# x's pieces, batch 2's first half and the stores in another order in a kernel that generates its adapter weights

**Trace summary.** How to read it: one execution, slowest core, us unless ns; L and a number is a source line. 1 busy time by engine, 2 the same in 40 slices (tenths; PEclk the granted TensorE clock), 3 DMA queues, 4 the chain that set the end, 5 groups by cost and what they waited for, 6 DMA issues and landing times.

```text
span 207.9 us, 3169 instructions
## 1 busy us (share of the span) xinstructions
PE 174.4 (84%) x1290; PEld 105.6 (51%) x1290; DVE 154.6 (74%) x62; ACT 57.4 (28%) x103; POOL 74.1 (36%) x58
## 2 busy tenths in 40 slices
PE   1044498779797979989899998899999999998992
PEld 0010053424252425858586684567673765668970
DVE  2368997898999999934476495849999999984553
ACT  2000105111111111425254453264442454434000
POOL 2000000000000000445365883576758669698000
PEclk9998869999999999999999999999999999999999
DMA  6999999999999999999999999999999999999987
GB/s 215 426 419 432 419 438 419 432 426 432 426 432 426 432 422 403 418 437 429 418 426 430 433 411 416 440 432 426 429 422 432 419 435 411 405 386 376 362 300 286
DMA packets 15161, 85.12 MB, mean 409 GB/s; under 512 B 1062, under 2 KB 8235, under 8 KB 10284
## 3 DMA queue, kind: packets, MB, share of 16 engines
q1 hardware_dynamic: 15136, 84.94, 99.1%
q10 hardware_dynamic: 12, 0.00, 0.0%
HBM read 76.55 MB, written 8.39 MB: 409 GB/s over the span
## 4 chain that ended last, share of the span: by engine, by line
PE 54%; DMA 31%; DVE 11%; ACT 1%; issue 1%; SPq 0%; DVEq 0%
DMA w<-in_L_cond_Wdd_dram 24%; PE acc L580 18%; PE dn L694 14%; DVE w L336 11%; PE bank L718 10%; PE bank L683 7%; DMA w<-in_L_cond_Wdu_dram 7%; PE gt L594 1%; PE bank L624 1%; PE gt L597 1%; PE gt L610 1%; ACT g_rows L413 1%; ACT down L463 0%; DVE xs L388 0%; ACT xt L455 0%
## 5 line engine op out<-in xcount | busy, mean ns | idle before, releaser
L336 DVE STREAM_TRANSPOSE w<-w 128x4096 f32<-128x4096 f32 (+1 forms) x38 | 142.4, 3763 | 38.2 <-DMA w<-in_L_cond_Wdu_dram 24.7
L580 PE MATMUL acc<-w,st 128*32 128x512 f32 (+1 forms) x608 | 65.6, 559 | 22.8 <-DVE w L336 22.4
L528 POOL TENSOR_TENSOR xs<-xs,bu_all 128x1024 f32<-128x1024 f32 x16 | 37.8, 2368 | 103.0 <-PE bank L683 103.0
L580 PEld LDWEIGHTS acc<-w,st 128*32 128x32 f32 x608 | 16.5, 112 | 57.1 <-issue 33.6
L718 PE MATMUL bank<-wu_b,down 128*128 128x128 f32 (+2 forms) x224 | 32.1, 294 | 1.0 <-issue 0.6
L694 PE MATMUL dn<-xt,wd_b 128*128 128x256 f32 x128 | 30.8, 384 | 1.6 <-ACT down L463 0.9
L718 PEld LDWEIGHTS bank<-wu_b,down 128*128 128x128 f32 x224 | 27.6, 191 | 8.3 <-issue 5.8
L535 POOL TENSOR_TENSOR xs<-up_s,xs 128x512 f32<-128x512 f32 x20 | 25.4, 1283 | 10.2 <-ACT up_s L473 10.2
L694 PEld LDWEIGHTS dn<-xt,wd_b 128*128 128x128 f32 x128 | 23.0, 190 | 5.9 <-issue 2.3
L413 ACT ACTIVATE g_rows<-acc 128x512 f32<-128x512 f32 x16 | 9.6, 598 | 46.9 <-PE acc L580 46.9
L455 ACT ACTIVATE xt<-bank 128x512 f32<-128x512 f32 x32 | 17.3, 596 | 11.6 <-PE bank L683 11.6
(11 more groups left out here) (34 smaller groups left out, 41.0 us busy)
## 6 DMA issues: line engine op xcount, KB each, us to landing
w<-in_L_cond_Wdd_dram SPq DMA_DIRECT2D x15, 2048.0 KB, 13.1
w<-in_L_cond_Wdu_dram SPq DMA_DIRECT2D x15, 2048.0 KB, 20.9
xs<-in_x_dram SPq DMA_DIRECT2D x8, 1024.0 KB, 21.6
out_dram<-xs SPq DMA_DIRECT2D x7, 512.0 KB, 5.5
out_dram<-xs SPq DMA_DIRECT2D x3, 1024.0 KB, 20.0
w<-in_L_cond_Wdd_dram SPq DMA_DIRECT2D x4, 512.0 KB, 13.3
w<-in_L_cond_Wdu_dram SPq DMA_DIRECT2D x4, 512.0 KB, 16.8
out_dram<-xs SPq DMA_DIRECT2D x6, 256.0 KB, 3.0
```

The source lines that it names most:

```text
L336: nc.vector.transpose(part, part).then_inc(w_turned, 1)
L528: nc.gpsimd.tensor_tensor(xs[:, b, i0:i0 + UNIT_I], xs[:, b, i0:i0 + UNIT_I], bu_pair, ALU.add).then_inc(bu_added, 1)
L580: last = nc.tensor.matmul(a[TILE * place:TILE * (place + 1), k0 * SIDE:k1 * SIDE] .rearrange("p (k l) -> p k l", l=SIDE), st[:, r, low * T ...
```

**Starting point.**

| what | value |
|---|---|
| time, median of 3 (lowest, highest) | 209.38 us (209.37, 209.58) |
| the profiled execution's own time | 209.74 us |
| its span | 207.9 us |
| TensorE matmul busy | 174.4 us, 84% |
| VectorE busy | 154.6 us, 74% |
| ScalarE busy | 57.4 us, 28% |
| GpSimd busy | 74.1 us, 36% |
| read, written | 76.55 MB, 8.39 MB |
| mean rate over the span | 409 GB/s |

**Task.**

```python
B, L, D = x.shape              # 4, 1024, 512; BN = H = 128, all float32
dWd = ((cond @ Wdd.T + bdd) * 0.1).reshape(B, BN, D)     # Wdd: 65536 x 128, 32 MB
dWu = ((cond @ Wdu.T + bdu) * 0.1).reshape(B, D, BN)     # Wdu: 65536 x 128, 32 MB
down = relu(einsum('bld,bnd->bln', x, Wd + dWd) + bd)
up = einsum('bln,bdn->bld', down, Wu + dWu) + bu
return x + up
```

**Change tried.** Load order: x's piece 1 moves ahead of Wdd's last chunk, pieces 5 and 6 move one chunk forward, and piece 7 moves from ahead of Wdu's chunk 15 to ahead of chunk 8. The store of batch 2's first half of D is issued ahead of chunk 15, and thus waits there for its units. Batches 0 and 1 are stored by three quarters and one quarter of D, the first four rows of batch 3 over the whole of D. TensorE turns five units early, only unit 15 of the down projection remains behind the stream, and 21 up units are finished in the stream (20 before, the last of which ran after the last sums). The last group's addition is split into batch 0 and batches 1 to 3.

```diff
@@ -55,31 +55,31 @@
 EARLY = 3
 UNITS = [(b, i, 4, q * QD, QD) for q in range(2) for b in range(EARLY) for i in range(0, I, 4)]
 UNITS += [(3, i, 2, 0, HALF) for i in range(0, 4, 2)]
-UNITS += [(b, i, 4, 2 * QD, QD) for b in range(EARLY) for i in range(0, I, 4)]
+UNITS += [(b, i, 4, 2 * QD, QD) for b in range(EARLY) for i in range(0, I, 4)] + [(3, 0, 4, 2 * QD, QD)]
 UNITS += [(0, 0, 2, 3 * QD, QD), (0, 2, 2, 3 * QD, QD), (0, 4, 4, 3 * QD, QD)]
 UNITS += [(b, i, 4, 3 * QD, QD) for b in range(1, B - 1) for i in range(0, I, 4)]
-UNITS += [(3, 0, 4, 2 * QD, QD), (3, 0, 4, 3 * QD, QD)] + [(3, i, 1, 0, D) for i in range(4, I)]
+UNITS += [(3, 0, 4, 3 * QD, QD)] + [(3, i, 1, 0, D) for i in range(4, I)]
 UP_UNITS = len(UNITS)
 BANK_COLS = 2 * HALF
-POOL_UNITS = 20
+POOL_UNITS = 21
 UP_RING = 3
 
 
 
-EARLY_TURNS, EARLY_DOWNS = 4, 3
-TURN_AT = {0: 4, 1: 5, 2: 6, 3: 7, 4: 8, 5: 9, 8: 10, 9: 11, 10: 12, 12: 13, 28: 14}
-DOWN_AT = {0: 3, 1: 4, 2: 5, 3: 6, 4: 7, 5: 8, 7: 9, 8: 10, 10: 11, 11: 12, 14: 13}
+EARLY_TURNS, EARLY_DOWNS = 5, 3
+TURN_AT = {0: 5, 1: 6, 3: 7, 4: 8, 5: 9, 6: 10, 7: 11, 10: 12, 11: 13, 19: 14}
+DOWN_AT = {0: 3, 1: 4, 2: 5, 3: 6, 5: 7, 6: 8, 7: 9, 8: 10, 9: 11, 11: 12, 13: 13, 20: 14}
 assert list(TURN_AT.values()) == list(range(EARLY_TURNS, DOWN_UNITS - 1))
-LATE = (DOWN_UNITS - 2, DOWN_UNITS - 1)
-assert list(DOWN_AT.values()) == list(range(EARLY_DOWNS, LATE[0]))
-UP_COUNT = {9: 1, 11: 1, 12: 1, 13: 1, 14: 1, 15: 1, 17: 1, 18: 1, 19: 1, 20: 1, 21: 1, 22: 1, 23: 2,
-            25: 2, 26: 1, 27: 2}
+LATE = DOWN_UNITS - 1
+assert list(DOWN_AT.values()) == list(range(EARLY_DOWNS, LATE))
+UP_COUNT = {9: 1, 11: 1, 12: 1, 13: 1, 14: 1, 15: 1, 16: 1, 17: 1, 18: 1, 19: 1, 21: 2, 22: 1, 23: 1,
+            24: 1, 25: 2, 26: 1, 27: 2, 28: 1}
 UP_AT, UP_BEFORE_LAST = {}, 0
 for _t, _n in UP_COUNT.items():
     UP_AT[_t] = list(range(UP_BEFORE_LAST, UP_BEFORE_LAST + _n))
     UP_BEFORE_LAST += _n
-UP_BEFORE_DOWN = {LATE[0]: POOL_UNITS + 6, LATE[1]: POOL_UNITS + 8}
-assert UP_BEFORE_LAST == POOL_UNITS - 1
+UP_BEFORE_DOWN = POOL_UNITS + 9
+assert UP_BEFORE_LAST == POOL_UNITS
 
 
 BANK_USE = [("x", m) for m in range(2 * EARLY_TURNS)]
@@ -87,17 +87,17 @@
     if _t in TURN_AT:
         BANK_USE += [("x", 2 * TURN_AT[_t]), ("x", 2 * TURN_AT[_t] + 1)]
     BANK_USE += [("up", e) for e in UP_AT.get(_t, ())]
-BANK_USE += [("up", UP_BEFORE_LAST), ("x", 2 * LATE[1]), ("x", 2 * LATE[1] + 1)]
+BANK_USE += [("x", 2 * LATE), ("x", 2 * LATE + 1)]
 BANK_USE += [("up", e) for e in range(POOL_UNITS, UP_UNITS)]
 USE_OF = {use: k for k, use in enumerate(BANK_USE)}
 
-X_LOAD_AT = {0: 1, 2: 2, 4: 3, 6: 4, 10: 5, 12: 6, 30: 7}
-
-
-
-STORES = [(b, slice(0, I), slice(0, HALF)) for b in range(3)] + [(3, slice(0, 4), slice(0, HALF))]
-STORES += [(0, slice(i, i + 2), slice(HALF, D)) for i in range(0, 4, 2)] + [(0, slice(4, I), slice(HALF, D))]
-STORES += [(b, slice(i, i + 4), slice(HALF, D)) for b in range(1, 3) for i in range(0, I, 4)] + [(3, slice(0, 4), slice(HALF, D))]
+X_LOAD_AT = {2: 2, 4: 3, 6: 4, 8: 5, 10: 6, 16: 7}
+
+
+
+STORES = [(2, slice(0, I), slice(0, HALF))] + [(b, slice(0, I), slice(0, 3 * QD)) for b in range(2)]
+STORES += [(b, slice(i, i + 4), slice(3 * QD, D)) for b in range(2) for i in range(0, I, 4)]
+STORES += [(2, slice(i, i + 4), slice(HALF, D)) for i in range(0, I, 4)] + [(3, slice(0, 4), slice(0, D))]
 STORES += [(B - 1, slice(i, i + 1), slice(0, D)) for i in range(4, I)]
 
 
@@ -266,6 +266,7 @@
                     c = TURN_CHUNKS * it + u
                     if isinstance(it, int) and c == CHUNKS - 1:
                         load_x(0)
+                        load_x(1)
                         load_last(wdd_chunks[c], u, c - RING_D + 1, last_loaded_d)
                         continue
                     load_chunk(wdd_chunks[c], u, c - RING_D + 1 if later(c, RING_D) else None)
@@ -301,14 +302,16 @@
             for t in range(CHUNKS):
                 if 2 * t in X_LOAD_AT:
                     load_x(X_LOAD_AT[2 * t])
+                if t == CHUNKS - 1:
+                    store(*STORES[0])
                 summed = CHUNKS + t - RING_U + 1 if t >= RING_U else CHUNKS + t - RING_D + 1 if t < RING_D else None
                 if t < CHUNKS - 1:
                     load_chunk(wdu_chunks[t], slot_u(t), summed)
                 else:
                     load_last(wdu_chunks[t], slot_u(t), summed, last_loaded_u)
 
-            stores = 0
-            for b, rows, cols in STORES:
+            stores = 1
+            for b, rows, cols in STORES[1:]:
                 store(b, rows, cols)
                 stores += 1
             sp.wait_ge(out_stored, 16 * stores)
@@ -344,14 +347,18 @@
             def add_last_group():
 
                 g, d = 2 * GROUPS - 1, slice(D - D // GROUPS, D)
-                total = wu_b[:, :, d].rearrange("p b (s c) -> p c s b", c=C)
                 base = base_u[:, d].rearrange("p (s c) -> p c s", c=C)
                 parts = gt[:].rearrange("p c (s a b) -> p c s a b", s=SQ, b=B)
                 dve.wait_ge(g_turned, g + 1)
-                nc.vector.tensor_tensor(total, parts[:, :, :, 1], base.unsqueeze(3).to_broadcast([P, C, SQ, B]),
-                                        ALU.add).then_inc(part1_added, 1)
-                dve.wait_ge(part1_added, 1)
-                nc.vector.tensor_tensor(total, parts[:, :, :, 0], total, ALU.add).then_inc(last_added, 1)
+                for n, batches in enumerate((slice(0, 1), slice(1, B))):
+                    count = batches.stop - batches.start
+                    total = wu_b[:, batches, d].rearrange("p b (s c) -> p c s b", c=C)
+                    nc.vector.tensor_tensor(total, parts[:, :, :, 1, batches],
+                                            base.unsqueeze(3).to_broadcast([P, C, SQ, count]), ALU.add
+                                            ).then_inc(part1_added, 1)
+                    dve.wait_ge(part1_added, n + 1)
+                    nc.vector.tensor_tensor(total, parts[:, :, :, 0, batches], total, ALU.add
+                                            ).then_inc(last_added, 1)
 
             def turn(it):
                 for u in range(TURN_CHUNKS):
@@ -481,8 +488,8 @@
             store_group(GROUPS - 3)
             copy_group(GROUPS - 2, (GROUPS - 2) % 2)
             copy_x_unit(0)
+            store_group(GROUPS - 2)
             copy_x_unit(1)
-            store_group(GROUPS - 2)
             copy_group(GROUPS - 1, (GROUPS - 1) % 2)
             store_group(GROUPS - 1)
             copy_x_unit(2)
@@ -490,6 +497,7 @@
             copy_down(0)
             copy_x_unit(3)
             copy_down(1)
+            copy_x_unit(4)
             copy_down(2)
             for t in range(STEPS - 2):
                 if t % 4 == 2:
@@ -504,10 +512,8 @@
                 for e in UP_AT.get(t, ()):
                     copy_up(e)
             copy_group(2 * GROUPS - 1, 1)
-            copy_up(UP_BEFORE_LAST)
-            copy_x_unit(LATE[1])
-            for j in LATE:
-                copy_down(j)
+            copy_x_unit(LATE)
+            copy_down(LATE)
 
         @block.gpsimd
         def _(pool):
@@ -556,9 +562,7 @@
                     add_group(t // 4)
                 for e in UP_AT.get(t, ()):
                     finish_unit(e)
-            for e in range(UP_BEFORE_LAST, POOL_UNITS):
-                finish_unit(e)
-            add_bu(LATE[1])
+            add_bu(LATE)
 
         @block.tensor
         def _(pe):
@@ -629,11 +633,11 @@
                     if low == 0 and later(it, 1):
                         pe.wait_ge(g_ready, 2 * it + n - 1)
                     if isinstance(it, int) and c == CHUNKS - 1:
+                        turn_x_unit(1)
                         sum_last(CHUNKS, u, acc[n])
                         continue
                     if isinstance(it, int) and c == CHUNKS - 2:
                         turn_x_unit(0)
-                        turn_x_unit(1)
                         turn_down_group(GROUPS - 2, 0)
                     sum_chunk(c + 1, low, u, acc[n])
                     if u == 3 and is_first(it):
@@ -655,7 +659,7 @@
                             pe.wait_ge(base_d_summed, 1)
                         if not (isinstance(it, int) and it == TURNS - 1):
                             turn_down_group(2 * it, 0)
-                    if not is_first(it) and not (isinstance(it, int) and u == LOWS):
+                    if not is_first(it) and not (isinstance(it, int) and u):
                         keep_busy(1 if u % LOWS == 0 else 2)
 
             def wait_bank(kind, n):
@@ -708,8 +712,8 @@
                 b, rows, cols = unit_at(e)
                 if cols.stop > max([unit_at(before)[2].stop for before in range(e)], default=0):
                     pe.wait_ge(group_added, min(cols.stop * GROUPS // D, GROUPS - 1))
-                    if cols.stop == D:
-                        pe.wait_ge(last_added, 1)
+                if cols.stop == D:
+                    pe.wait_ge(last_added, 1 if b == 0 else 2)
```

(16 more changed lines are left out.)

**Outcome.** Run time went up by 0.81%.

The change made the kernel slower: 211.07 us median (209.97 to 212.71, six executions) against 209.38 us (209.15 to 209.58, six). The ratio is 1.0081, with a 95% interval of 1.0048 to 1.0113. Executions of the kernel before lie within 0.4 us of each other, those of the changed one within 2.7 us: 209.97 us at a mean granted clock of 0.986, and 210.88 to 212.71 us at 0.946 to 0.966. The profiled one took 211.81 us, with a span of 210.0 us, 2.1 us above that of before.

The account below looks back on a forecast made before the run. Transfers were taken to set the pace, with stores the second limit. TensorE ending 1.2 us sooner, less about 0.4 us lost at the stores, gave 0.8 us off 209.38: 208.6 us, between 207.6 and 210.0.

Parts of the forecast that it names:

- a gain of 0.8 us: Whole kernel: TensorE ends at about 203.0 us, 1.2 us sooner; about 0.4 us is lost at the stores, leaving 0.8 us.
- in both places the transfers set the pace, so the loads cost the same in any order: Both reordered places: transfers set the pace, so loading Wdu (given as 16 MB) and x (8 MB) costs the same in any order.
- Piece 7 of x was to delay the last chunks by 2.4 us: End of the Wdu stream: x's last piece precedes chunks 8 to 14, so VectorE ends at 188.6 us, 2.4 us later.
- The last sums were to end at 189.3 us: End of the Wdu stream: VectorE ends its chunks at 188.6 us and the last sums end at 189.3.
- The work behind the stream: TensorE after the last sums: 56 matmuls, one row, a down unit and three rows from 191.5 us, ending at about 203.0.
- The loss at the stores: Final stores: 7.3 MB left at about 187.2 us last until 206 to 207.5, losing about 0.4 us of the gain.
- The rival named as strongest, four stores of 512-byte rows at half the rate: Final stores: half rate adds 2.8 us to a full queue, giving about 210.4 us; any slower result had chance 0.27.

**Why the prediction was wrong.**

The forecast was 208.6 us, faster, with a range of 207.6 to 210.0; measured were 211.07 us, slower.

Two parts are told apart here. The early part loads x's piece 1 ahead of Wdd's last chunk, turns unit 1 behind chunk 14's sums and drops two filler matmuls behind chunk 13. The late part is the rest: piece 7 ahead of Wdu's chunk 8, more work inside the stream, the new stores and the split addition.

**The main cause: both parts lose. The early part, to which the forecast gave no term, makes 1.0 of the 1.7 us; the late part, forecast as a gain of 0.8 us, loses 0.7.** With the early part put back and the rest of the change kept, the time was 210.19 us against 209.48 for the kernel before; for the whole it was 211.07 against 209.38. Five of the six executions of the whole lie above all five with the early part put back, though the intervals of the two ratios (1.0048 to 1.0113, 1.0002 to 1.0061) overlap at the edge. Of the 2.5 us by which the forecast was off, the late part is thus 1.5 and the early part 1.0.

**The step that failed first: "in both places the transfers set the pace, so the loads cost the same in any order".** The loads did keep their pace, but TensorE has next to no slack behind them. With the early part alone in the kernel before, the time was 212.87 us against 209.48. VectorE reached chunk 14 at 176.99 us as before (177.22), and TensorE began the last sums at 188.41 instead of 184.85. (That step also counts Wdu as 16 MB; it is 32 MB in 16 chunks. No term of the sum uses it.)

**What the early part costs is in the main a stretch of low clock at 94 us.** In the profile of the early part alone TensorE's clock falls from 2.4 to 1.2 GHz there for 6.8 us, just where it turns the last Wdd groups and begins the down projection. The first Wdu sums come at 106.7 us instead of 102.6, and 3.6 of these 4.1 us are left at the end of the stream. With the fillers kept, and no such stretch in the profile, they come at 103.9: the order costs 1.3 us there and the low clock 2.8. Each edit alone is harmless or nearly so: without the fillers but in the old order 209.56 us against 209.62, in the new order with the fillers 210.16.

**Why the clock falls there is open.** Of the four profiled kernels with both edits three have the low stretch: the early part alone, the change with the old stores, and the change with batch 2's half store behind the loads. The whole change does not have it, and none of the four without both edits does. TensorE's gaps before that place (piece 1 of x makes the last Wdd sums wait for their parts, and the missing fillers leave about a microsecond free) go with it but do not decide it. The whole change, in its profiled execution, had a gap of 1.53 us where the early part alone had 1.03, and kept 2.4 GHz. One of the four executions with the new order and the fillers kept took 213.41 us, so the fillers may make the stretch rarer and not exclude it. The Trainium skill, "TensorE: Matmul & The Clock Gate", Part 1, has the array's clock halved by a gate that follows how busy the engine has recently been, and tells of one kernel whose number of matmuls at the lower clock at its start differed between runs. The runs agree that this differs between executions of the same code, here in mid-kernel too. The changed kernel with only its half store moved took 209.99 us at a mean clock of 1.0 in one execution, and 212.97 at 0.965, with 1.2 GHz at 94 us, in another.

**Where the low stretch lies sets its price.** One of 6.8 us at 94 us costs 2.7 to 2.8 us. Other low clocks mostly cost nothing: the kernel before took 209.57 to 209.68 us in one series, whatever its mean clock (0.959 to 1.0), and the late part alone 210.10 to 210.37 at 0.959 to 0.994. There are exceptions without any edit: one of fourteen executions of the kernel before in the other series took 210.76 us at 0.948, where the rest took 209.19 to 209.71. And the executions of the changed kernel at the highest clocks, with its half store in either place (209.97 to 210.22 us at 0.986 to 1.0), are as fast as the late part alone. So inside the whole change the early part costs nothing that shows when the clock stays up.

**The profiled execution of the changed kernel is another case.** It has no low stretch at 94 us, but one from 48 to 58 us, ahead of every edited instruction, and the rate falls to 346 GB/s in the slice behind it. From 48 to 150 us it moves 419 GB/s where the kernel with the late part alone moves 425, which is 1.4 us of loads, and its chunk 14 begins 1.7 us later. Whether the change has a part in the stretch at 48 us is open: a stretch of the same length at 36 to 47 us cost the kernel with the late part alone nothing.

**Piece 7 of x was to delay the last chunks by 2.4 us: right.** With the late part alone chunk 14 began at 179.64 us, 2.4 later than before (177.22). That the store ahead of chunk 15 hides there was not said but implied; VectorE went through both chunks in 8.95 us, as before, and with the store moved behind them no execution beat the fastest of the changed kernel.

**The last sums were to end at 189.3 us; with the late part alone they ended at 189.9.** The forecast kept the order of before, in which no up unit stands directly ahead of them. Now one runs from 186.86, and the sums follow it in the queue.

**The work behind the stream was sized right.** From the end of the sums to the last matmul 13.7 us were forecast. With the late part alone it took until about 203.7 us, 13.8 us.

**The loss at the stores was sized at half.** 0.4 us were to be lost; it was 0.85, the growth of the time from the last addition to the end (3.85 us against 3.0). The queue has more to do behind the ready units than before, 4.2 MB of stores against 3.7 (by the lists of stores), about 1.4 us. But its next store can be issued only at 193.69 us instead of 191.12, because the last sums end later. So it stands idle for 1.1 us between 193 and 196 us, and the last megabytes crowd behind the last addition.

**The rival named as strongest, four stores of 512-byte rows at half the rate, did not come.** These rows moved at 288 GB/s while their queue was busy, rows of 1 KB at 344, of 1.5 KB at 376, of 2 KB at 379. The 1.05 MB of the four stores thus took 3.6 us instead of 3.0, 0.6 us more and not 2.8. The wider rows give that back: by the packet times of each kernel's trace all stores need 23.4 us of a full queue in the new shapes and 23.7 in the old. (The rival's 210.4 us does not follow from its terms either: 208.6 and 2.8 make 211.4.)

In the spans of the profiled executions the late part alone is 3.0 us later, 3.5 us shorter and 0.85 us of stores: 0.4 us slower (208.3 against 207.9 us). The medians are 0.7 us apart. So even without the early part the forecast gain of 0.8 us was a loss.

**What to carry to other kernels.**

Ask of every moved load what the engine behind it does while it waits, and whether that engine has slack to win the time back; a DMA share near 1 says that the loads are a limit, not that they are the only one. Two edits that are harmless alone, a gap here and a filler less there, went together with a low stretch of TensorE's clock in three of four profiles here; the price is set by where that stretch lies. When executions of one kernel lie 3 us apart, list time and granted clock of each before reading one profile as the cause. A shorter tail behind a stream gains only if the next stores are ready when the queue has moved the ready ones; a stream that ends later takes that away.

**What the runs showed of the hardware.**

Leaving out two 512-column filler matmuls changed nothing in one order of the loads (209.56 against 209.62 us) and went with a stretch of 6.8 us at 1.2 GHz some 11 us later in another. In that stretch a half unit's turn took 1.71 us instead of 0.88, and the group's turn about twice as long. Low stretches of 3 to 17 us during the Wdd half occurred in every profile, and in most cost nothing that shows.

Stores moved the slower the shorter their rows, even with all engines of the queue busy: 288 GB/s for rows of 512 bytes, 344 for 1 KB, 376 for 1.5 KB and 379 for 2 KB with the late part alone, where the loads moved about 430. That fits the rate lost beside stores while loads still run, 385 to 416 GB/s between 175 and 190 us at a busy share of 0.99 to 1.05.
